# Loading, first normalisation and projections: three programs in sequence against one program with the attention

**Profile.** The page is one execution under the profiler, slowest core; times in us unless marked ns, Lnnn a source line. Parts: engine busy times, 40 slices in busy tenths (PEclk is TensorE's granted clock), DMA queues, the critical chain, the costliest instruction groups (busy, mean ns, idle before and its releaser), DMA issues. The chain is left out here.

```text
span 1732.9 us, 28436 instructions
## 1 busy us (share of the span) xinstructions
PE 1584.8 (91%) x9912; PEld 1112.8 (64%) x9912; DVE 928.4 (54%) x1751; ACT 805.0 (46%) x1687; POOL 485.1 (28%) x532
## 2 busy tenths in 40 slices
PE   0699999999999999999999999839999997579998
PEld 0466666666666666666666666538999996346566
DVE  4255555655655775555555556641222222678784
ACT  0355454554554555445545545304444443244454
POOL 1033333333333333333333333201111112544210
PEclk9999999999999999999999999959999998799999
DMA  1100000000000000010000000074565553200000
GB/s 52 34 1 12 2 13 13 1 14 13 1 13 13 2 13 4 11 37 1 13 13 1 13 4 1 25 249 165 200 200 200 199 199 125 88 25 13 25 13 25
DMA packets 60516, 88.68 MB, mean 51 GB/s; under 512 B 6956, under 2 KB 47640, under 8 KB 60408
## 3 DMA queue, kind: packets, MB, share of 16 engines
q1 hardware_dynamic: 57000, 77.93, 13.8%
q0 software_dynamic: 3408, 9.31, 1.6%
HBM read 77.92 MB, written 9.31 MB: 50 GB/s over the span
## 5 line engine op out<-in xcount | busy, mean ns | idle before, releaser
L665 DVE TENSOR_SCALAR_CACHE_REDUCE at_probs<-ps,at_ctx_nmx 128x1024 f32<-128x1024 f32 x256 | 318.6, 1282 | 291.6 <-PE ps L399 291.6
L571 ACT ACTIVATE at_pt<-ps 128x512 f32<-128x512 f32 x256 | 138.9, 595 | 487.8 <-PE ps L413 487.8
L373 POOL TENSOR_SCALAR at_probs<-at_probs,at_rden 128x1088 f32<-128x1088 f32 x256 | 297.0, 1173 | 171.7 <-DVE at_rden L673 171.7
L564 ACT ACTIVATE at_probs<-at_probs,at_nmx 128x1088 f32<-128x1088 f32 x256 | 306.5, 1202 | 8.4 <-DVE at_probs L665 8.0
L413 PEld LDWEIGHTS ps<-ident,at_probs 128*128 128x128 f32 x2048 | 227.1, 141 | 119.1 <-issue 65.2
L413 PE MATMUL ps<-ident,at_probs 128*128 128x128 f32 x2048 | 272.8, 276 | 2.4 <-ACT at_pt L571 2.4
L399 PE MATMUL ps<-at_k_nat,at_q_nat 64*128 64x512 f32 x1024 | 254.4, 615 | 6.7 <-issue 2.6
L434 PE MATMUL ps<-at_pt,at_v_tok 128*64 128x256 f32 x2048 | 249.3, 385 | 0.0
L434 PEld LDWEIGHTS ps<-at_pt,at_v_tok 128*64 128x64 f32 x2048 | 135.7, 136 | 94.6 <-issue 37.4
L679 DVE COPY at_pt<-ps 128x512 f32<-128x512 f32 x256 | 164.4, 684 | 43.3 <-PE ps L413 43.1
L368 POOL COPY at_probs<-at_s_ctx 128x128 f32<-128x128 f32 x128 | 37.0, 289 | 537.1 <-PE ps L419 388.9
(11 more groups left out here) (244 smaller groups left out, 1816.2 us busy)
## 6 DMA issues: line engine op xcount, KB each, us to landing
ex_w1s<-in_L_ffn_w SPq DMA_DIRECT2D x39, 1024.0 KB, 4.9
ex_w<-in_L_ffn_w SPq DMA_DIRECT2D x8, 1024.0 KB, 11.8
ex_b2r<-in_L_ffn_b SPq DMA_DIRECT2D x39, 128.0 KB, 4.4
slot_results<-ex_y SPq DMA_DIRECT2D x39, 128.0 KB, 4.2
at_w_pair<-in_L_xattn_Wkv SPq DMA_DIRECT2D x32, 128.0 KB, 2.3
x_sb<-in_x SPq DMA_DIRECT2D x1, 2048.0 KB, 8.9
at_w_pair<-in_L_xattn_Wq SPq DMA_DIRECT2D x16, 128.0 KB, 2.3
at_wo<-in_L_xattn_Wo SPq DMA_DIRECT2D x16, 128.0 KB, 2.1
```

Of the source, the lines that this page charges most:

```text
L373: nc.gpsimd.tensor_scalar(cols, cols, rden[:, g % SLOTS, h:h + 1], 1.0, ALU.mult, ALU.mult).then_inc(normed, 1)
L564: nc.scalar.activation(cols, cols, ACT.Exp, bias=nmx[:, s, h:h + 1], scale=-1.0, accum_out=den[:, s, h:h + 1]).then_inc(exp_done, 1)
L571: nc.scalar.activation(pt[:, (m // 2) % 2, 0, 4 * i:4 * i + 4, (m % 2) * P:(m % 2) * P + P], ps[:, TB + i, :].rearrange("p (c q) -> p c q" ...
L665: nc.vector.tensor_scalar(probs[:, s, token_cols(h)], psf[:, 1024 * h:1024 * h + TOK], -1.0, ctx_nmx[:, t // 4, c:c + 1], ALU.mult, ALU.mi ...
```

**Starting point.**

| what | value |
|---|---|
| time, median of three runs | 1739.81 us (1735.18 to 1744.22) |
| time of the profiled execution | 1734.66 us |
| its span | 1732.9 us |
| mean granted TensorE clock | 0.973 |
| PE (matmul) busy | 1584.8 us, 91% |
| DVE (VectorE) busy | 928.4 us, 54% |
| ACT (ScalarE) busy | 805.0 us, 46% |
| POOL (GpSimd) busy | 485.1 us, 28% |

**Reference program.**

```python
def _layernorm(x, axis=-1, eps=1e-05):
    m = jnp.mean(x, axis=axis, keepdims=True)
    v = jnp.var(x, axis=axis, keepdims=True)
    return (x - m) / jnp.sqrt(v + eps)

# in _L0_xattn_ref, with an affine _layernorm of its own (mean, variance, rsqrt(v + EPS), then * w + b):
    xn = _layernorm(x, ln1_w, ln1_b)              # x here is ctx_1024
    ln = _layernorm(latents, ln2_w, ln2_b)        # latents is the normalised x
    q = ln @ Wq
    kv_input = jnp.concatenate([xn, ln], axis=-2)
    kv = kv_input @ Wkv
    k, v = jnp.split(kv, 2, axis=-1)              # then 16 heads of 64, softmax attention, @ Wo

# the whole
    x = x + _L0_xattn_ref(ctx_1024, _layernorm(x, axis=-1), L0_xattn_Wq, L0_xattn_Wkv, ...)
    x = x + _L0_ffn_ref(_layernorm(x, axis=-1), ...)       # 8 experts, top 2
    x = x + _L1_xattn_ref(_layernorm(x, axis=-1), ctx_1024, mask_BxSxS2_bk0, ...)
    x = x + _L1_ffn_ref(_layernorm(x, axis=-1), ...)
```

**Patch.** The two preparing functions are removed, and their work goes into the attention's block. `x` arrives in four transfers of four tiles each, with the weights and the small vectors issued between them. VectorE takes one set of statistics for each tile (`bn_stats`, `bn_aggr`), forms `eps*(v + eps) + v` for four tiles at a time, and GpSimd raises that to -0.5, so that one subtraction and multiplication replaces the two normalisations. The result goes to `rows` (16 tiles, already there for the second normalisation). TensorE turns each quarter into two PSUM banks, and ScalarE writes it to `ln_t`. The first two quarters, which hold batch 0, come before the query and key projections; the last two, which hold batch 1, are turned after the keys of batch 0 and before the unit "kv". The first `scores` waits for all four quarters. The context's normalised transpose is scaled, shifted and doubled straight out of PSUM. The 128 steps and all that follows are as before. Lines of the two removed functions, which stand above in full, are left out.

```diff
-def layer_norm_transposed(nc, tag, x, h, ps, ident, affine, out_t):
...
-def load_and_prepare(nc, a, x_sb, ctx_sb, ctx_t, ctx_ln_t, ident, ps, vecs):
...
-def perceiver_attention(nc, a, x_sb, ln_t, ctx_ln_t, ident, ps, gamma, beta, rows, logits, rows_dram, rows_stored):
+def perceiver_attention(nc, a, x_sb, ctx_sb, ctx_t, vecs, ln_t, ident, ps, aff, rows, logits, rows_dram, rows_stored):
+    gamma, beta = aff["L0_ffn_gamma"], aff["L0_ffn_beta"]
     NQ = TPB
     PAIRS_ALL = BATCH * PAIRS
@@ -224,7 +65,9 @@
     FIRST = [("q", 0, 0), ("q", 0, 1), ("k", 0, 0), ("k", 0, 1), ("kv", 0, 0), ("v", 0, 0), ("v", 0, 1), ("cs", 0, 0)]
-    FIRST_BANK = dict(zip(FIRST, (0, 1, 2, 3, CB, 4, 5, CB)))
+    FIRST_BANK = dict(zip(FIRST, (0, 1, 2, 3, 2, 4, 5, CB)))
+    QUARTER = 4
+    TURN_BANK = (0, 2, CB, 0)
     FINISH = [(kind, PAIRS - 1, i) for i in range(4) for kind in ("lt", "gt")]
@@ -296,6 +139,16 @@
         neghalf = sb("neghalf", [P, 2, 2])
         gw_loaded, ln_stats, ln_ve, ln_pow, ln_small, ln_rows, ln_x = (
             sem(n) for n in ("gw_loaded", "ln_stats", "ln_ve", "ln_pow", "ln_small", "ln_rows", "ln_x"))
+        ve0, power0, half0 = sb("ve0", [P, TILES + 1]), sb("power0", [P, TILES + 1]), sb("half0", [P, TILES + 1])
+        veps, cmv, csix = sb("veps", [P, QUARTER]), sb("cmv", [P, 2]), sb("csix", [P, 6])
+        cn = sb("cn", [P, D])
+        vrows = sb("vrows", [VROWS, P])
+        x_loaded = [sem(f"x_loaded{q}") for q in range(QUARTER)]
+        ctx_loaded, vec_loaded, id_zero, id_ready = (sem(n) for n in ("ctx_loaded", "vec_loaded", "id_zero", "id_ready"))
+        first_stats, first_ve, first_pow, first_rows, first_turned, first_put = (
+            sem(n) for n in ("first_stats", "first_ve", "first_pow", "first_rows", "first_turned", "first_put"))
+        ctx_stats, ctx_pow, ctx_normal, ctx_turned, ctx_out, vec_turned, vec_out = (
+            sem(n) for n in ("ctx_stats", "ctx_pow", "ctx_normal", "ctx_turned", "ctx_out", "vec_turned", "vec_out"))
         zeroed, ctx2_done = sem("zeroed"), sem("ctx2_done")
         w_loaded, wo_loaded = ([sem(f"{n}{i}") for i in range(2)] for n in ("w_loaded", "wo_loaded"))
         c_done, c_act, c_dve, c_max = sem("c_done"), sem("c_act"), sem("c_dve"), sem("c_max")
@@ -330,7 +183,20 @@
                 p = k % PAIRS
                 sp.dma_start(wo[:, k % 2, :], a["L0_xattn_Wo"][p * P:(p + 1) * P, :]).then_inc(wo_loaded[k % 2], 16)
+            x_rows = a["x"].rearrange("b (t p) d -> p (b t) d", p=P)
+            def load_x(q):
+                some = slice(4 * q, 4 * q + 4)
+                sp.dma_start(x_sb[:, some, :], x_rows[:, some, :]).then_inc(x_loaded[q], 16)
+            load_x(0)
+            sp.dma_start(ctx_sb[:], a["ctx_1024"].rearrange("b s d -> (b s) d")).then_inc(ctx_loaded, 16)
+            load_x(1)
             load_weights(0)
+            load_x(2)
+            for name, (r0, r1) in vector_columns().items():
+                sp.dma_start(vrows[r0:r1, :], a[name].rearrange("(c p) -> c p", p=P)).then_inc(vec_loaded, 16)
+            load_x(3)
             load_weights(1)
             load_wo(0)
             load_wo(1)
@@ -352,6 +218,22 @@
         @block.gpsimd
         def _(pool):
+            nc.gpsimd.memset(ident[:], 0.0).then_inc(id_zero, 1)
+            nc.gpsimd.memset(half0[:], -0.5).then_inc(id_zero, 1)
+            pool.wait_ge(id_zero, 2)
+            nc.gpsimd.affine_select(out=ident[:], in_=ident[:], compare_op=ALU.not_equal, fill=1.0, base=0,
+                                    pattern=[[-1, P]], channel_multiplier=1).then_inc(id_ready, 1)
+            def first_power(q):
+                some = slice(4 * q, 4 * q + 4)
+                pool.wait_ge(first_ve, 2 * q + 2)
+                nc.gpsimd.tensor_tensor(power0[:, some], ve0[:, some], half0[:, some], ALU.pow).then_inc(first_pow, 1)
+            first_power(0)
+            pool.wait_ge(ctx_stats, 3)
+            nc.gpsimd.tensor_tensor(power0[:, TILES:], ve0[:, TILES:], half0[:, TILES:], ALU.pow).then_inc(ctx_pow, 1)
+            for q in range(1, QUARTER):
+                first_power(q)
             nc.gpsimd.memset(k_ctx[:, :, :], 0.0).then_inc(zeroed, 1)
             nc.gpsimd.memset(v_ctx[:, :, :], 0.0).then_inc(zeroed, 1)
             nc.gpsimd.memset(neghalf[:, :, :], -0.5).then_inc(zeroed, 1)
@@ -491,10 +373,44 @@
                                               start=True, stop=True)
                 mm.then_inc(c_done, 1)
+            def turn_first(q):
+                pe.wait_ge(first_rows, 4 * q + 4)
+                for c in range(DC):
+                    for t in range(4):
+                        mm = nc.tensor.transpose(ps[:, TURN_BANK[q] + c, t * P:(t + 1) * P], rows[:, 4 * q + t, c * P:(c + 1) * P], ident[:])
+                    mm.then_inc(first_turned, 1)
+            def turn_ctx(src, bank):
+                for c in range(DC):
+                    mm = nc.tensor.transpose(ps[:, bank, c * P:(c + 1) * P], src[:, c * P:(c + 1) * P], ident[:])
+                mm.then_inc(ctx_turned, 1)
+            pe.wait_ge(id_ready, 1)
+            pe.wait_ge(ctx_loaded, 16)
+            turn_ctx(ctx_sb, 4)
+            turn_first(0)
+            pe.wait_ge(vec_loaded, 16 * len(VECTORS))
+            nc.tensor.transpose(ps[:, 5, 0:VROWS], vrows[:, :], ident[0:VROWS, 0:VROWS]).then_inc(vec_turned, 1)
+            turn_first(1)
+            pe.wait_ge(ctx_normal, 1)
+            turn_ctx(cn, CB)
             for u in FIRST:
+                if u[0] == "q":
+                    pe.wait_ge(first_put, 2 * u[2] + 2)
+                if u[0] == "k" and u[2] == 0:
+                    pe.wait_ge(first_put, 4)
+                if u[0] == "kv":
+                    pe.wait_ge(ctx2_done, DC)
+                    turn_first(2)
+                    pe.wait_ge(c_act, act_after[("q", 0, 1)])
+                    turn_first(3)
+                    pe.wait_ge(c_act, act_after[("k", 0, 0)])
+                if u[0] == "v":
+                    pe.wait_ge(ctx_out, DC + 1)
                 shared(u, FIRST_BANK[u], ("kv", 0, 0) if u[0] == "cs" else None)
             before = None
             last = FIRST[-1]
+            pe.wait_ge(first_put, 2 * QUARTER)
             pe.wait_ge(c_act, act_after[last])
             pe.wait_ge(c_dve, dve_after[last])
             for g in range(LAST):
@@ -576,10 +492,31 @@
                 nc.scalar.activation(pt_ctx[:, (m // 2) % 2, (m % 2) * P:(m % 2) * P + P], ps[:, CTX_B, 0:P],
                                      ACT.Copy).then_inc(t_act, 1)
+            def put_first(q):
+                for c in range(DC):
+                    act.wait_ge(first_turned, DC * q + c + 1)
+                    nc.scalar.activation(ln_t[:, c, 4 * q * P:4 * (q + 1) * P], ps[:, TURN_BANK[q] + c, :], ACT.Identity,
+                                         bias=b_in[:, c:c + 1], scale=w_in[:, c:c + 1]).then_inc(first_put, 1)
+            w_in, b_in = aff["L0_xattn_ln2_w"], aff["L0_xattn_ln2_b"]
+            w_ctx, b_ctx = aff["L0_xattn_ln1_w"], aff["L0_xattn_ln1_b"]
+            act.wait_ge(ctx_turned, 1)
             for c in range(DC):
-                nc.scalar.activation(ctx2[:, c], ctx_ln_t[:, c, :].rearrange("p (b k) -> p b k", b=BATCH).unsqueeze(2)
-                                     .to_broadcast([P, BATCH, 2, CTX]), ACT.Copy).then_inc(ctx2_done, 1)
+                nc.scalar.activation(ctx_t[:, c, :], ps[:, 4, c * P:(c + 1) * P], ACT.Copy).then_inc(ctx_out, 1)
+            act.wait_ge(vec_turned, 1)
+            nc.scalar.activation(vecs[:, :], ps[:, 5, 0:VROWS], ACT.Copy).then_inc(ctx_out, 1)
+            act.wait_ge(ctx_out, DC + 1)
+            put_first(0)
+            put_first(1)
+            act.wait_ge(ctx_turned, 2)
+            for c in range(DC):
+                nc.scalar.activation(ctx2[:, c], ps[:, CB, c * P:(c + 1) * P].rearrange("p (b k) -> p b k", b=BATCH).unsqueeze(2)
+                                     .to_broadcast([P, BATCH, 2, CTX]), ACT.Identity, bias=b_ctx[:, c:c + 1],
+                                     scale=w_ctx[:, c:c + 1]).then_inc(ctx2_done, 1)
             for u in FIRST:
+                if u[0] == "kv":
+                    put_first(2)
+                    put_first(3)
                 from_shared(u, FIRST_BANK[u])
             for g in range(LAST):
                 early, late = shared_units(g)
@@ -686,6 +623,43 @@
                     dve.wait_ge(c_done, UNIT[("wo", k - 2, i)] + 1)
                 nc.vector.tensor_copy(ot[:, k % 2, 2 * i * P:2 * (i + 1) * P], ps[:, OB, 0:2 * P]).then_inc(o_done, 1)
+            def first_statistics(q):
+                dve.wait_ge(x_loaded[q], 16)
+                tiles = range(4 * q, 4 * q + 4)
+                for t in tiles:
+                    nc.vector.bn_stats(six[:, t, :], x_sb[:, t, :]).then_inc(first_stats, 1)
+                dve.wait_ge(first_stats, 8 * q + 4)
+                for t in tiles:
+                    nc.vector.bn_aggr(mv[:, t, :], six[:, t, :]).then_inc(first_stats, 1)
```

(53 more changed lines are left out.)

**Estimate beforehand.** A chain of x landing, VectorE passes, transposes and a weight wait was taken to bound the start; 17 + 9.2 + 4 + 6.2 = 36.4 us to the first score product, 37 less, so 1739.8 - 37 = 1703 us, range 1693 to 1714.

**Effect.** New time over old: 0.975, so faster.

| | before | after |
|---|---|---|
| time, median | 1741.84 us (1735.18 to 1744.22, 4 runs) | 1696.98 us (1695.23 to 1697.49, 4 runs) |
| profiled execution | 1734.66 us | 1697.49 us |
| its span | 1732.9 us | 1695.8 us |
| first projection starts | 58.09 us | 16.40 us |
| first score product starts | 73.36 us | 32.32 us |

The ratio of the times is 0.975, with a 95% interval of 0.9736 to 0.9765: 41 to 46 us. The median before is that of the three runs named above and a fourth; thirteen other runs of the same kernel, made beside later experiments, have a median of 1739.11 us, which puts the gain at 42.1 us. The first score product comes 41.04 us earlier.

The account below looks back on a forecast made before the run.

Parts of the forecast that it names:

- The first quarter of x: Start of the kernel: the first of four transfers of x lands near 4.5 us.
- VectorE's two quarters with the context: Before the first projection: half of two passes 5.3, aggregates about 2, power waits 1.5, context 1; done at 14.5 us.
- GpSimd's powers: In VectorE's work on quarters 0 and 1: waiting on powers takes 1.5 us.
- The first projection: After VectorE's work: transposes of quarter 1 and context, 2.5 us, with the ln_t write behind, put its start at 17 us.
- Batch 1's rows: VectorE's work on quarters 2 and 3 should end near 22 us, under the projections.
- the write of quarter 1 to `ln_t`: Behind the transposes of quarter 1 and the context, ahead of the first projection at 17 us; no separate time given.
- Queries and keys: TensorE's projections after the first projection starts: 9.2 us, as before.
- The turns of quarters 2 and 3: Transposes now standing in TensorE's line before the first score product: 2 us each, 4 in the sum.
- From the context's keys to the first score product: From unit "kv" to the first score product: 6.2 us remain, taken from the old trace.
- the attention's 128 steps would not change: From the first score product on nothing changes, so the whole 37 us gain reaches the end.
- The feared other rhythm: 128 attention steps settle into another rhythm between engines: 4.5% each costs 46 us, about 1749 us; slower overall 0.02.

**Why the prediction was right, and which of its terms were too large.**

The main cause: up to the first score product of the attention the kernel before was one chain, with VectorE's normalisation as its longest part, and the change shortens that chain by 41.04 us (first score product at 32.32 us in place of 73.36). All of it reaches the end: the measured time went from a median of 1741.84 to 1696.98 us, ratio 0.975 (0.9736 to 0.9765), and by 42.1 us against the 1739.11 us of thirteen other runs of the kernel before.

What each part is worth, by runs that had it alone or took it back alone, read at the start of the first score product:

- **One variance** for two normalisations is the largest part. Alone in the old three programs it gave 14.1 us (time 1724.6 against 1737.9); taken back in the changed kernel it cost 17.2 us (1715.1 against 1697.0).
- **Batch 0's queries and keys before batch 1 is turned** (that is, transposed on TensorE). Held back until all of the normalised input stood ready, they cost 5.4 us.
- **x in four transfers.** One transfer of 2 MB in their place cost 4.55 us; the statistics started at 9.13 us in place of 4.77.
- **One program**, with the weights asked for at the start and the transposes beside VectorE's work on the next quarter: with the three others taken back together the changed kernel still reached the first score product 10.05 us before the old one. VectorE's statistics started 4.14 us earlier there (9.38 us, when x had landed, against 13.52, when the second program began). Weights asked for early in the old kernel moved the first score product by 3.2 us. The rest was not separated further.

Taken back one by one the first three cost 17.22 + 5.37 + 4.55 = 27.1 us, together 31.0; with the 10.05 that are left this is the whole 41.04. The parts are not independent, and most of the 3.9 us between the two sums is slack. In the changed kernel batch 1's rows are ready at 21.65 us and TensorE, busy with batch 0, comes to them at 24.32, and to the last quarter about 0.9 us later. The second normalisation put back alone makes the last rows ready 18.0 us later (39.68 us), but part of that falls into this slack: of its 17.2 us only 14.7 are delay, the other 2.6 the slower pace of TensorE. With the projections held back behind the rows, nothing hides it.

The prediction said that the gain lies ahead of the first score product, that nothing behind it changes, and that the sum is 37 us, for 1703 us. Step by step:

- The first quarter of x was to land at 4.5 us, and statistics started at 4.77. VectorE's two quarters with the context were to take until 14.5 (the terms given add up to 14.3), and took until 14.47, 1.54 us of it waits for GpSimd's powers, which were put at 1.5. The first projection was put at 17 and came at 16.40. Batch 1's rows were put at 22 and were done at 21.65, under the projections. These held.
- One step ahead of the first projection did not: the write of quarter 1 to `ln_t` was said to stand before it. ScalarE made that write from 15.36 to 16.99 us, beside the first projection, which needs quarter 0 alone. The sum had given this step no time of its own.
- Queries and keys were put at 9.2 us "as before", and took 7.92 from the first projection to the next turn. In the kernel before TensorE had waited 4.61 us for weights just ahead of them and its first matmuls of this kind took up to 1221 ns against 592 at full pace; in the changed one it came to them busy with turns, the first still took 1062 ns, but 592 ns was reached sooner. This term was 1.3 us too large.
- The turns of quarters 2 and 3 (eight transposes each) were put at 2 us each, the 1.97 us of the old trace. They took 1.74 together (24.32 to 26.06). The old figure was that of turns at half pace, each after a wait of 1.77 us and more; behind 8 us of matmuls the same instructions run at twice that pace. This term was 2.3 us too large, the largest miss.
- From the context's keys to the first score product 6.2 us were put, and 6.26 measured.
- That makes 32.3 where 36.4 was said; the forecast gain of 37 us was 41. The other 2 us of the 6 between 1703 and 1697 lie within the spread of the kernel before (1734 to 1744 over its runs).
- That the attention's 128 steps would not change held exactly: from the first score product to the last 1019.8 us went by before (73.4 to 1093.2) and after (32.3 to 1052.1). The feared other rhythm did not come.

The two profiled spans differ by 37.1 us only, not 41. Behind the first score product the trace of before has 1659.5 us, and seven other traces with the same code there, two of them kernels with the old three programs, 1662.6 to 1663.6. So it is the one trace of before that was short, by about 4 us, within the spread of its times. Up to the tail's feed-forward both traces agree within 0.5 us (1490.3 us from the first score product before, 1490.8 after), and the 3.5 us come behind it, in a stage that the change doesn't touch. There the granted clock differs. Of the first 36.3 us of that stage, before and then after (length; busy us and count of TensorE's matmuls, its weight loads, VectorE, ScalarE and GpSimd; granted clock, DMA share, GB/s):

```profile
1563.70:1600.00 36.30, 32.71 (x152) 22.23 (x151) 29.05 (x52) 17.54 (x28) 17.46 (x12) 1.00 0.05 15
1523.10:1559.40 36.30, 32.70 (x135) 22.22 (x134) 26.54 (x49) 16.32 (x25) 15.75 (x11) 0.91 0.05 15
```

The one trace of before kept the full clock and put 152 matmuls into this stretch, the changed kernel's 135; in the next 40 us the clock was 0.96 against 0.91. The six other traces have 0.91 in both stretches. The spread of the kernel before goes with the same column: of its twenty runs beside the experiments the two fastest (1733.99 and 1734.11 us) had a mean granted clock of 0.973, the three slowest (1743.70 to 1744.41) 0.964, the rest (1737.26 to 1740.06) 0.969 to 0.971. Why the clock differs between executions of one kernel is not shown.

The Trainium skill's page "TensorE: Matmul & The Clock Gate", in "Part 1: The HAM clock gate", says that the half clock is the default and that activity releases it. The traces agree: with the second normalisation put back TensorE idled 4.99 us, the granted clock stood at 0.50, which is 1.2 GHz, in the 3.4 us after it, and eight transposes took 1.94 us against 1.07 us before the idle time; with TensorE busy the clock then averaged 0.78 over the next 4.5 us. At the start of the kernel the clock column does not agree, as it reads 1.00, but the durations do: eight transposes took 1.97 us there.

The Trainium skill's page "DMA: Bandwidth & Descriptors", under "Rules for kernel authors", advises to issue a transfer early and wait for it late. The weights asked for early in the old kernel agree, with the first projection 3.00 us earlier.

**What to carry to other kernels.**

At the start of a kernel draw the chain up to the first instruction of the long loop, and cut it there: drop repeated passes by algebra (two normalisations are one division by `sqrt(v + eps*(v + eps))`), load and process in pieces, and let the dense engine begin on the first piece. Such a gain is worth its microseconds and no more, and the start time of one instruction in the trace measures it far better than the total does: 3.2 us were plain there, where the ratio of the totals left them unclear. When work moves to a place where TensorE is already busy, don't price it by durations from a place where it was mostly waiting; here that put the transposes at 4 us where they took 1.74. And when two single traces differ by a few microseconds in a stage that the change doesn't touch, compare the granted clock there first.

**What the runs showed of the hardware.**

- **The granted clock's record does not show the slow start.** In all eight traces it reads 1.00 from 0 us on, which would be 2.4 GHz, while eight 128x128 transposes take 1.97 us (at 9.57 and 14.21 us in the changed kernel, at 40.31 in the kernel before), a mean of 424 to 428 ns each. With the second normalisation put back the same eight take 1.94 us, 424 ns each, at a recorded 0.50, and 1.07 us, 276 ns each, right behind the projections. So the early pace is that of the half clock, and the durations tell it where the column doesn't. In windows of the changed kernel (columns as above),

```profile
0.00:16.40 16.40, 5.15 (x22) 4.23 (x22) 9.78 (x42) 4.36 (x9) 3.30 (x10) 1.00 0.67 202
16.40:24.40 8.00, 8.00 (x18) 3.52 (x18) 5.03 (x20) 3.29 (x6) 2.92 (x5) 1.00 0.00 1
```

- **The same sixteen matmuls of the first projections took 6.97 to 9.84 us from start to start.** They took 6.97 behind 16 transposes and a gap of 0.97 us (projections held back), 7.92 behind 2.2 us of transposes and no gap (the changed kernel), and 9.06 and 9.84 behind a wait of 4.6 us for weights (the kernel before, and the same with one variance). So they are slower behind a long wait than behind transposes, but what TensorE did just before does not fix the figure: the last two have the same wait and differ by 0.8 us.
- **GpSimd's power grows with its columns**: 0.56 us for 1, 1.01 to 1.25 for 4 and 2.92 for 16. By quarters four of them sum to more than one of 16 columns (4.3 us), but only two of them stand in the chain, and VectorE waited 0.40 and 1.14 us for them.
